# Edge counts in 20 half-width buckets, with an unrolled edge network, a three-set sort and an edge loop three tiles ahead

## The edit

The sort now makes 20 buckets (10 destination blocks times 2 halves of the sources), each padded to pairs of tiles. A count is of one pair and 626 columns wide; all 104 pairs are written out without a loop, with three PSUM slots, and one wide VectorE operation makes the destination one-hots of four pairs where ScalarE and VectorE made them tile by tile. The bias and skip matmuls are spread over the pairs. `cnt_d` is cleared by VectorE in the sort, not by GpSimd ahead of the scatter. The sort has three sets of one-hots in place of two. The records lie by lane in DRAM. The edge network transposes whole records (no GpSimd copies), is written out, and runs its layers staggered over three banks. The edge loop makes products three tiles ahead in place of two and drops two waits. The second half of x is loaded on SyncE's queue.

```diff
+SBUFS = 3
+HALF = N // 2 + 1
+SPAN = 2 * HALF
+NBK = 2 * NB
+NPAIR = NT // 2
+WP = 4
+AHEAD = 3
@@ SyncE
+            sp.dma_start(x_sb[:, HB:, :], a["x"].rearrange("(b p) n -> p b n", p=NP)[:, HB:, :]).then_inc(s_x_in1, 16)
@@ GpSimd
-            pool.memset(cnt_d[:], 0).then_inc(s_const0, 1)
...
-            with pool.Fori(0, G // 4) as i:
-                for q in range(2):
-                    pool.wait_ge(s_ft_ps, i * 2 + (q + 1))
-                    for hf in range(2):
-                        ins = pool.tensor_copy(fsl[:, q, :, hf * 8:hf * 8 + 8],
...
@@ TensorE, counts
-            def count_groups(g0, pairs):
-                with pe.Fori(0, pairs) as i:
...
-                        for k in range(GT):
-                            for q in range(3):
-                                n0, n1 = q * 512, min(N, (q + 1) * 512)
-                                ins = t.matmul(PS[:NP, 3 * par + q, 0:n1 - n0], oh_dst[:, par * GT + k, 0:NP],
-                                               oh_src[:, par * GT + k, n0:n1], start=(k == 0), stop=(k == GT - 1))
+            def count_pair(n):
+                pe.wait_ge(s_oh_ok, n + 1)
+                if n % WP == 0:
+                    pe.wait_ge(s_oha_ok, n // WP + 1)
+                if n >= 3:
+                    pe.wait_ge(s_cnt_left, n - 2)
+                for e in range(2):
+                    for q, (n0, n1) in enumerate(((0, 512), (512, HALF))):
+                        ins = t.matmul(PS[:NP, 2 * (n % 3) + q, 0:n1 - n0], oh_dst[:, n % (2 * WP), :, e],
+                                       oh_src[:, 2 * (n % WP) + e, n0:n1], start=(e == 0), stop=(e == 1))
+                ins.then_inc(s_cnt_ps, 1)
@@ TensorE, edge network
+            def layer1(blk):
+                pe.wait_ge(s_ft_cp, blk + 1)
+                if blk >= 1:
+                    pe.wait_ge(s_hid_ok, silu_no[1, blk * 4 - 1])
+                for s in range(4):
+                    r, w = slice(32 * s, 32 * s + 32), width(blk) * 128
+                    t.matmul(PS[:, s, 0:w], w_m1[r, :], fT[r, blk % 2, 0:w], start=True, stop=True, tile_position=(32 * s, 0))\
                         .then_inc(s_mlp_ps, 1)
...
+            for n in range(NCH + 2):
+                if n < NCH:
+                    layer2(n)
+                    if n % 4 == 1 and n // 4 + 1 < NCH // 4:
+                        feat_transposes(n // 4 + 1)
+                    if fresh(n):
+                        layer1(n // 4 + 1)
+                if n >= 2:
+                    layer3(n - 2)
@@ VectorE, counts
-            def onehots(g, par):
-                dve.wait_ge(s_pslot_ok, g + 1)
-                for k in range(GT):
-                    if k < GT - 1:
-                        v.tensor_scalar(oh_dst[:, par * GT + k, 0:NP], iota_src[:, 0:NP], pslot[:, par, GT + k:GT + k + 1], None, ALU.is_equal)
-                    ins = v.tensor_scalar(oh_src[:, par * GT + k, :], iota_src[:], pslot[:, par, k:k + 1], None, ALU.is_equal)
+            def dst_onehots(w):
+                if w >= 2:
+                    dve.wait_ge(s_cnt_ps, WP * (w - 1))
+                v.tensor_tensor(oh_dst[:, w % 2 * WP:(w % 2 + 1) * WP],
...
+                                .to_broadcast([128, WP, NP, 2]), ALU.is_equal).then_inc(s_oha_ok, 1)
+
+            def src_onehots(n):
+                if n >= WP:
+                    dve.wait_ge(s_cnt_ps, n - WP + 1)
+                for e in range(2):
+                    ins = v.tensor_scalar(oh_src[:, 2 * (n % WP) + e, 0:HALF], iota_src[:, 0:HALF],
+                                          srt_s[:, 2 * n + e:2 * n + e + 1], None, ALU.is_equal)
                 ins.then_inc(s_oh_ok, 1)
...
+                dstv = cnt_d[:, bass.ds(k * HALF, HALF)]
+                v.tensor_tensor(dstv, cnt_ev[:, n % 3, :], dstv, ALU.add).then_inc(s_cnt_flushed, 1)
@@ VectorE, edge loop
+                    if m + AHEAD < TP:
+                        products(m + AHEAD, par, i * (2 * TP) + (TP * par + m + AHEAD), None, i * 32 + 16 * (par + 1))
```

More of the change, by code:

```diff
@@ L34 @@
 LEAD = 2
+HALF = N // 2 + 1
[3 more added lines that the diff above has]
+WP = 4
+SKIP0 = 3
+NQ = 4
+NDG = G // 2
+DGB = 4
+NSM = 17
+AHEAD = 3
 assert NB % WR == 0 and G % 4 == 0
@@ L351, in build @@
         s_recs_clear = sem("s_recs_clear")
+        s_rec_ld1 = sem("s_rec_ld1")
         s_rows_cp = sem("s_rows_cp")
@@ L421, in build, with width, fresh, products_in_order @@
         s_gath = [sem(f"s_gath{k}") for k in range(2 * GT)]
+        s_h3_out = [s_h3_out0, s_h3_out1, s_h3_out2]
         block = ctx.enter_context(nc.Block())
+        NCH = -(-NDG // DGB) * 4
+        def width(blk):
+            return min(DGB, NDG - blk * DGB)
+        def fresh(n):
+            return n % 4 == 3 and n + 1 < NCH
+        def products_in_order():
+            yield from ((1, s) for s in range(4))
+            for n in range(NCH + 2):
+                if n < NCH:
+                    yield 2, n
+                if fresh(n):
+                    yield from ((1, n + 1 + s) for s in range(4))
+                if n >= 2:
+                    yield 3, n - 2
+        def silus_in_order():
+            yield from ((1, s) for s in range(4))
+            for n in range(NCH + 2):
+                if n < NCH:
+                    yield 2, n
+                if fresh(n):
+                    yield 1, n + 1
+                if n >= 2:
+                    yield 3, n - 2
+                if fresh(n):
+                    yield 1, n + 2
+                if 4 <= n < NCH and n % 4 <= 1:
+                    yield 1, n + 2
+        mm_no = {key: k + 1 for k, key in enumerate(products_in_order())}
+        silu_no = {key: k + 1 for k, key in enumerate(silus_in_order())}
+        def turn(layer, n):
+            return 2 * n if layer == 2 else 2 * n + 5
+        def mlp_bank(layer, n):
+            return (4, 5, 7)[turn(layer, n) % 3]
+        def bank_free(layer, n):
+            k = turn(layer, n) - 3
+            while k >= 0:
+                key = (2, k // 2) if k % 2 == 0 else (3, (k - 5) // 2)
+                if key in silu_no:
+                    return silu_no[key]
+                k -= 3
+            return 0
         def kview(w):
@@ L446, in _ @@
             flat = recs.rearrange("(q p e) k -> q p (e k)", p=128, e=EMP)
-            nq = (G + 2) * GS // (128 * EMP)
-            for q in range(nq):
+            for q in range(NQ):
                 sp.dma_start(flat[q], empty.rearrange("p e k -> p (e k)")).then_inc(s_recs_clear, 16)
@@ L451, in _ @@
             sp.dma_start(b_rows[0:1, :], a["L0_gnn_b_skip"].rearrange("(a n) -> a n", a=1)).then_inc(s_small_in, 16)
+            for q in range(8):
+                sp.dma_start(w_m1[q * RW + R_F:q * RW + R_F + 8, q % 2 * HID:(q % 2 + 1) * HID], a["L1_gnn_W_mlp1"])\
+                  .then_inc(s_small_in, 16)
             for q in range(2):
-                sp.dma_start(w_m1[q * 8:q * 8 + 8, q * HID:(q + 1) * HID], a["L1_gnn_W_mlp1"]).then_inc(s_small_in, 16)
                 sp.dma_start(w_m2[q * HID:(q + 1) * HID, q * HID:(q + 1) * HID], a["L1_gnn_W_mlp2"]).then_inc(s_small_in, 16)
@@ L502, in load_recs @@
             def load_recs(pair, par):
[L503 to L504 removed]
+                sp.dma_start(gld[:, par, :], recs.rearrange("(p i t) k -> i p (t k)", i=NDG, t=TP)
+                             [bass.ds(pair, 1), :, :].rearrange("i p k -> (i p) k"))\
                   .then_inc(s_gld_in0 if par == 0 else s_gld_in1, 16)
@@ L553, in _ @@
                 pool.memset(w64[:, r:r + 1], float(64 ** r))
+            for r in range(WP):
+                pool.memset(w32[:, r:r + 1], float(32 ** r))
             pool.memset(gidx[:], 0).then_inc(s_const0, 1)
-            pool.iota(gi, pattern=[[1, G + 2]], base=0, channel_multiplier=0)
             pool.iota(iota_src[:], pattern=[[1, N]], base=0, channel_multiplier=0, allow_small_or_imprecise_dtypes=True)
@@ L781, in _ @@
                 for r in range(4):
-                    ins = t.matmul(PS[0:1, 7, w * (G // 2):(w + 1) * (G // 2)], w64[:, r:r + 1], ind[:, :, 4 * (r % 2) + 2 * w + r // 2],
+                    ins = t.matmul(PS[0:1, 7, w * (G // 2):(w + 1) * (G // 2)], w64[:, r:r + 1], ind[:, :, 4 * w + r],
                                    start=(r == 0), stop=(r == 3))
+            for r in range(WP):
+                ins = t.matmul(PS[0:1, 7, G:G + NPAIR // WP], w32[:, r:r + 1], ind_k[:, r:NPAIR:WP], start=(r == 0), stop=(r == WP - 1))
             ins.then_inc(s_gc_ps, 1)
@@ new lines, in skip_part @@
+            def skip_part(b, k):
+                if k < 0:
+                    if b >= 2:
+                        pe.wait_ge(s_skip_cp, b - 1)
+                    t.matmul(PS[:NP, 6 + b % 2, :], ones[:, 0:NP], b_rows, start=True, stop=False)
+                    return
+                ins = t.matmul(PS[:NP, 6 + b % 2, :], xT[:, k, b * NP:(b + 1) * NP], w_skip[:, k, :], start=False, stop=(k == KT - 1))
+                if k == KT - 1:
+                    ins.then_inc(s_skip_ps, 1)
```

(224 more changed lines are left out.)

243 lines of the change are left out of this document (83 added, 160 removed).

## The program it belongs to

```python
edge_index = stack([src, dst])                 # 21250 edges (20000 random ones and 1250 loops), sorted by dst
x = ln(x + gat(x))        # 8 heads: e = leaky(a_src[src] + a_dst[dst]); softmax over dst; sum of alpha * h[src]
                          # (self loops added); batch norm, gelu, plus x @ W_skip + b_skip
x = ln(x + mace(x))       # h = edge_attr_8; three times h = 1.679 * silu(h @ W / sqrt(k)); tpw = h @ W_mlp4 / 8
                          # messages from x_up[src], tpw and edge_attr_4; segment_sum over dst; linear out
x = ln(x + kan_gat(x))    # one softmax over edges, aggregate, silu and 8 splines, matmuls with base_w and spline_w
x = ln(x + sage(x))       # relu(w @ [x, mean of x over the edges])
```

## The kernel as it stood

| what | from the profile |
|---|---|
| span | 1820.3 us |
| TensorE matmul busy | 1544.0 us, 85% |
| VectorE busy | 1392.2 us, 76% |
| ScalarE busy | 800.0 us, 44% |
| GpSimd busy | 546.5 us, 30% |
| softmax maxima on VectorE (L1670) | 80 of 1454 ns |
| clearing of `cnt_d` on GpSimd (L571) | one of 10643 ns |
| 900 to 1100 us, in the edge loop | VectorE 99%, TensorE 97% busy |

### One profiled run, no edit

One profiled execution on the slowest core, in us unless ns is written; L12 is line 12 of the kernel. 1 busy time (PEld: TensorE's weight loads), 2 busy tenths in 40 slices (PEclk: granted clock), 3 DMA queues, 4 the chain that ended last, 5 costly groups with the idle time before them and its releaser, 6 DMA issues.

```text
span 1820.3 us, 25693 instructions
## 1 busy us (share of the span) xinstructions
PE 1544.0 (85%) x7887; PEld 841.6 (46%) x7887; DVE 1392.2 (76%) x2160; ACT 800.0 (44%) x1776; POOL 546.5 (30%) x540
## 2 busy tenths in 40 slices
PE   1878986668878888657999999969989989999997
PEld 1455554433353333344666666754534434444443
DVE  8877889969959999967999999869377627733223
ACT  1286556556645555444555555533054324412000
POOL 1688888624300100016666666200000000002000
PEclk8999999978879999978999999979999999999999
DMA  5001000032311120016666666401002211120000
GB/s 169 4 6 8 6 6 5 5 86 103 110 51 47 52 70 28 15 60 191 193 187 192 185 193 187 72 1 46 0 24 69 69 46 56 60 92 0 6 23 28
DMA packets 62394, 125.26 MB, mean 69 GB/s; under 512 B 19161, under 2 KB 22795, under 8 KB 62346
## 3 DMA queue, kind: packets, MB, share of 16 engines
q0 software_dynamic: 22944, 58.12, 12.7%
q1 hardware_dynamic: 32126, 54.33, 9.1%
q10 hardware_dynamic: 7276, 12.20, 2.0%
HBM read 109.12 MB, written 15.29 MB: 68 GB/s over the span
## 4 chain that ended last, share of the span: by engine, by line
PE 58%; DVE 22%; issue 9%; ACT 5%; DMA 4%; DVEq 2%; ACTq 0%; POOL 0%; POOLq 0%; SPq 0%
PE PS L1084 17%; PE PS L970 6%; DVE arena L1705 6%; PE PS L1132 5%; PE PS L1052 5%; PE PS L848 4%; PE PS L955 3%; PE PS L797 3%; DVE arena L1701 3%; DVE arena L1617 3%; DMA x_sb<-in_x 2%; DVE arena L1834 2%; PE PS L1128 2%; PE PS L1120 2%; PE PS L807 2%
## 5 line engine op out<-in xcount | busy, mean ns | idle before, releaser
L1084 PE MATMUL PS<-arena 128*125 128x512 f32 x720 | 314.2, 599 | 12.2 <-ACT arena L1457 6.6
L578 POOL DMA_INDIRECT recs<-arena x170 | 238.7, 1404 | 51.7 <-issue 50.8
L1398 ACT ACTIVATE arena<-arena,gslot 128x32 f32<-128x32 f32 x832 | 182.1, 307 | 158.3 <-DVE arena L1824 158.3
L638 POOL DMA_INDIRECT arena<-xup,gidx x208 | 197.7, 951 | 118.1 <-DVE arena L1834 52.9
L970 PE MATMUL PS<-arena 128*32 128x128 f32 (+1 forms) x3328 | 220.3, 306 | 12.2 <-DVE arena L1834 6.4
L904 PE MATMUL PS<-arena 125*128 125x512 f32 (+1 forms) x480 | 190.4, 534 | 44.2 <-DVE arena L1705 44.2
L1084 PEld LDWEIGHTS PS<-arena 128*125 128x125 f32 x720 | 136.8, 190 | 189.1 <-issue 189.1
L970 PEld LDWEIGHTS PS<-arena 128*32 128x32 f32 x3328 | 171.9, 109 | 111.6 <-issue 41.6
L1834 DVE TENSOR_TENSOR arena<-PS,arena 128x768 f32<-128x768 f32 x208 | 196.8, 946 | 0.0
L645 POOL CAST arena<-cnt_s 125x1250 f32<-125x1250 uint16 x10 | 12.6, 1304 | 494.3 <-PE PS L1084 494.3
L904 PEld LDWEIGHTS PS<-arena 125*128 125x128 f32 x480 | 86.0, 191 | 148.5 <-issue 77.9
(11 more groups left out here) (296 smaller groups left out, 2188.5 us busy)
## 6 DMA issues: line engine op xcount, KB each, us to landing
arena<-in_spline_wT SPq DMA_DIRECT2D x16, 1024.0 KB, 5.4
arena<-uv_rows SPq DMA_DIRECT2D x14, 610.4 KB
h_rows<-arena ACTq DMA_DIRECT2D x26, 256.0 KB, 2.1
arena<-h_rows SPq DMA_DIRECT2D x26, 256.0 KB
arena<-as_rows SPq DMA_DIRECT2D x8, 610.4 KB
arena<-xup,gidx POOLq DMA_INDIRECT x208, 3.6
recs<-arena POOLq DMA_INDIRECT x170, 2.7
x_sb<-in_x ACTq DMA_DIRECT2D x2, 1250.0 KB
```

The lines of the kernel that those rows point to most:

```text
L578: pool.indirect_dma_start(out=recs, out_offset=bass.IndirectOffsetOnAxis(pos[:, c:c + 1], 0), in_=rec[:, c, :], in_offset=None).then_inc(s ...
L638: pool.indirect_dma_start(out=ring[:, m, :], out_offset=None, in_=xup, in_offset=bass.IndirectOffsetOnAxis(gidx[:, par, slot_of(m):slot_of ...
L1084: ins = t.matmul(PS[:NP, b, :], basis[:, slot, (k * HB + b) * NP:(k * HB + b + 1) * NP], w_sp[:, slot, k * D:(k + 1) * D], start=(first an ...
L1398: ins = A(sel4[:, s, y * DB:(y + 1) * DB], eq4[:, m // 4, s * DB:(s + 1) * DB], ACT.Copy, scale=gslot[:, par, c + R_Y + y:c + R_Y + y + 1])
```

## On the chip

The edit saved 3.3% of the run time.

The changed kernel takes 1763.6 us (median of 8 runs, 1759.08 to 1767.14) against 1824.3 us for the kernel before beside it: a ratio of 0.9668, 95% interval 0.9651 to 0.9685, 61 us less. The profiled execution has a span of 1760.2 us, 60.1 less than before.

What follows compares the result with a forecast made beforehand. Two strings bound the heads, VectorE's counting and maxima and GpSimd's scatter plus edge network; both ending 85 us earlier (near 423 and 420 us), with at most 4 us from the edge loop, gave 1740 us, range 1718 to 1768.

Steps and rivals of the forecast that it cites:

- two strings: Before the heads: VectorE's sort, counting and maxima beside GpSimd's scatter plus edge network; both still end together, 85 us earlier.
- The counting: VectorE's edge counting: 1.15 us a pair, 104 times, 120 us in place of 200.
- The VectorE string: VectorE's sort, counting, count transposes and 80 maxima: some 85 us shorter, ending near 423 us.
- The network: Edge network after the scatter: 65 to 75 us in place of 120, ending near 420 us.
- the scatter's rate: GpSimd's scatter: 1.71 us a column with issue, 290 us for 170, starting about 15 us earlier, ending near 340.
- its way to the slower side: Scatter beside denser VectorE work slows to 2.3 us a column, ends at 440, network at 525; kernel takes 1842 us.
- The edge loop: Edge loop, VectorE at 99% and TensorE at 97%: products three tiles ahead bring at most 4 us.

## Review

### Why the time came out above the forecast but inside its range

**The frame was right: two strings meet at the heads, and both have to get shorter.** The prediction took the work up to 508 us as maxima on VectorE on one side and scatter plus edge network on the other, with the later one setting the heads. The main cause of the 61 us is that the edge network became 60.7 us shorter (71.2 us from the load of its records to its last store, against 131.9), while the new counting took the maxima out of its way (first one at 310.2 us instead of 391.4). Which of the network's edits gave how much (whole-record transposes without GpSimd copies, no loops, staggered layers, the faster load) no run took apart. Neither part does it alone: with the old network put back into the changed kernel the time was 1819.5 us, with an interval that includes the old time; with the new network alone in the kernel before it was 1811.0 us, 13.6 less. Together they give 61. Delaying the maxima until the scatter was done gave 1770.8 us, because then the maxima ended last.

**The counting was sized nearly right.** It was put at 1.15 us a pair and 120 us; it took 1.13 us in its steady part and 129 in all. The VectorE string was put at 85 us shorter; the first maximum came 81 us earlier.

**The network was sized right.** It was put at 65 to 75 us in place of 120, counted from the end of the record load to the last store; so counted it took 67.3 in place of 121.3.

**The failed step: the scatter's rate was taken as a constant of 1.71 us a column, ending near 340 us.** The forecast had both strings end together, at 423 and 420 us. The maxima did end at 426, but the scatter began at 50.7 us as foreseen and ended at 376.6, 1.92 us a column with issue, so the network's last store came at 449.2 and the heads waited for it. The prediction had this as its way to the slower side, at 2.3 us a column. The lost 36 us (326 for 170 columns against 290 before) lie in two places. The 27 columns from 311 us on took 2.13 us each instead of the 1.40 of the mean before: about 20 us. Seven columns elsewhere (the first four, at 3.09 us each, and one each of 5.21, 5.08 and 3.95) lose 17 more by the same count. Timeline of the changed kernel, VectorE and GpSimd, at two of them:

```profile
54.22 7.24 DVE L1613 TENSOR_TENSOR_SCAN arena<-arena 125x3400 f16<-125x3400 uint16 x1
55.55 6.90 POOL L641 DMA_INDIRECT recs<-arena  x1 [0.30 <-issue]
...
62.76 1.17 POOL L641 DMA_INDIRECT recs<-arena  x1 [0.30 <-issue]
...
294.48 3.65 DVE L1724 TENSOR_SCALAR arena<-cnt_d 125x12500 bf16<-125x12500 uint16 x1
295.21 3.95 POOL L641 DMA_INDIRECT recs<-arena  x1 [0.30 <-issue]
```

A column begun inside the scan, or inside the long TENSOR_SCALAR at 294.48 us, lasts until a microsecond after that operation's end; the one after the scan takes 1.17 us. Before the change GpSimd was clearing the counts at the time of the scan. The columns of 5.21 and 5.08 us stand beside rows of shorter operations with two on-chip inputs, of 0.3 us and of 0.8 to 1.2 us each; other columns beside the second kind take 1.2 to 1.9 us, and what singles that one out stays open.

**What holds it is the form of the VectorE operation beside it, not its being busy and not the 16-bit type.** With the maxima left out, the 26 columns from 311 us on took 1.18 us and the kernel 1731.5 us. With the same maxima on 32-bit operands the columns took 2.08 us on average (2.46 for most, as in the changed kernel) and the kernel 1761.1. With maxima of one input, VectorE equally full, they took 1.18 and the kernel 1739.1. So the two-input form of the maxima costs 24.5 us in the changed kernel. That form differs in two things, the second on-chip input and the 1250 elements written out. Gathers of the edge loop, which take 0.94 to 0.98 us beside products with a wide output but only one on-chip input, speak for the input; for the scatter the two were not separated. Nor is a single input always harmless: the 3.65 us TENSOR_SCALAR above has one and held its column for 3.95 us.

The 24.5 us are about the gap between the forecast 1740 and the measured 1763.6, and that they fit so well is partly chance. In the run with one-input maxima the scatter ended at 350.2, not at 340: its late columns cost 1.48 us with issue, less than the 1.71 assumed, but the slow ones at the start were not in the forecast.

The Trainium skill (SBUF — State Buffer, Who interferes with whom) says that a VectorE instruction with two SBUF inputs contends with a GpSimd instruction that reads SBUF, and that one with a single input outside the two-port modes does not: for the maxima the runs agree, 2.46 against 1.18 us. Whether the TENSOR_SCALAR of 3.65 us ran in such a mode no run shows. The Trainium skill also infers there that generating the descriptors of such a transfer is not held by a two-input `tensor_tensor`; for the two-input maximum, beside this scatter, the measurement decides otherwise (2.46 us). Beside the two-input TENSOR_TENSOR operations of the sort (85 to 137 us) most columns took 1.58 to 1.9 us, also more than 1.18.

**A second misreading did not show in the time.** The prediction let the network's start follow from the scatter before as after the change. In the kernel before, the load at 376.05 us waited for ScalarE's last copies of counts, so the counting held both strings. After the change the scatter holds the load, at 377.99. The start of the network gained nothing, and the counting's 75 us went to the maxima only.

**The edge loop** was put at 4 us at most. It gained 1.9 us in the trace, given back before the spline layer. No run took it apart.

### What to carry over

Before pricing a shorter stage, ask for every string that meets at the same point what releases its first step: a stage shortened on one string pays only as far as the other one follows, and two parts of which one brings 14 us alone, and the other too little to tell from nothing (5 us), can bring 61 together. A rate read beside one kind of neighbour does not hold beside another: a scatter issued by GpSimd ran at 1.18 us a column beside an idle VectorE or one-input maxima, at 2.46 beside most two-input maxima of 1.46 us, and at 3.95 beside a one-input TENSOR_SCALAR of 3.65. So look at which operations will stand beside it after the change, of which form, and how long each is.

### What the runs showed of the hardware

GpSimd's indirect scatter can be held until about a microsecond after the end of the VectorE instruction that it was begun beside: a column took 6.90 us beside a two-input scan of 7.24, 3.95 us beside a one-input TENSOR_SCALAR of 3.65, and 2.46 us beside two-input maxima of 1.46, in 16 and in 32 bits alike, against 1.18 us alone. Ten one-input reductions of 1.37 us in a row did not stretch it at all. GpSimd's indirect gathers, 0.94 to 0.98 us each, were not stretched by products of 0.95 us with one input on-chip and one in PSUM.
